# Two graph convolutions whose edge sums are split into slots of a known destination block and slots of any block

## The chip, the core and the metric

The kernel runs on one core of one Trainium2 chip. The metric is the device time of one execution in microseconds (us). TensorE (PE in the rows) multiplies matrices, VectorE (DVE), ScalarE (ACT) and GpSimd (POOL) work element by element, SyncE (SP) issues DMAs. A difference of about 0.5% is what a measurement of this kernel can tell from none.

## The reference

Four graph layers run one after the other over 3125 nodes of 16 features and 103125 edges, with a layer norm after each: a two-hop sum (L0), a sheaf layer (L1), two graph convolutions (L2) and an EGNN of four layers (L3). The change is in L2 alone:

```python
def gcn_conv(x, src, dst, W, b):
    n = x.shape[0]
    loop = jnp.arange(n, dtype=src.dtype)
    s = jnp.concatenate([src, loop])
    d = jnp.concatenate([dst, loop])
    deg = jax.ops.segment_sum(jnp.ones_like(d, dtype=x.dtype), d, num_segments=n)
    dinv = jnp.where(deg > 0, jax.lax.rsqrt(deg), 0.0)
    norm = dinv[s] * dinv[d]
    h = x @ W
    msg = h[s] * norm[:, None]
    out = jax.ops.segment_sum(msg, d, num_segments=n)
    return out + b
...
h = gcn_conv(x, src, dst, W1, b1)
h = jax.nn.relu(h)
out = gcn_conv(h, src, dst, W2, b2)
```

## The kernel before

The nodes lie in 25 blocks (`BLOCKS`) of 125 (`BN`). A first stage, `sort_edges`, puts every edge into a slot. A tile has 256 slots of one source block, in two halves (`SUBS`) of 128 slots, one per partition. Four tiles (`GROUP`) make a turn, 107 turns (`TURNS`) the whole. In each turn, tiles 0 and 2 are filled with chunks of 64 slots whose destination block is the same for all 64 (it stands in `dst_block_of_chunk`), tiles 1 and 3 with edges of any destination block. The EGNN stage makes use of that already; the convolutions before the change treat all four tiles alike.

`conv_edges` runs once for each convolution, and its engines run side by side, tied by semaphores. SP loads the one-hot matrix of the sources, 125 KB for two tiles, into one of the two halves of `one_hot_chunk` as soon as TensorE has used it (`load_chunks`). TensorE does two things for each tile. `fetch` (L1357) picks the scaled rows of the slots out of a node block, a table held as three bf16 parts of 16 columns, with three accumulating matmuls for each half of 128 slots. `sums` (L1365) adds the rows up by destination: the one-hot of the destination's place in its block (f32, 128 slots by 125) times the rows spread over all 25 blocks (f32, 400 columns). Between the two VectorE spreads the rows (L1398): 16 values times a one-hot of 25 blocks, 400 elements for each half tile. Once a turn VectorE makes that one-hot of the blocks (L1391, L1392). GpSimd makes the one-hot of the places (L1330, L1336). ScalarE has nothing to do.
## Time and profile before

| what | us |
|---|---|
| median of 3 runs (lowest, highest) | 9433.25 (9407.86, 9452.81) |
| the profiled execution | 9383.42 |
| its span | 9381.7 |
| sort_edges and first pass, about | 0 to 2540 |
| sheaf layer's edges, about | 2540 to 4270 |
| edges of convolution 1 | 4337 to 5025 |
| edges of convolution 2 | 5050 to 5739 |
| EGNN and read-out | 5740 to the end |

The busy time of an engine counts what lies between the start and the end of its instructions; a matmul's end is modelled, so a TensorE that shows no gap need not be at its limit. PEclk is the clock that was granted to TensorE, 1.00 for 2.4 GHz. In the timeline an entry merges like neighbours of one engine, and its length runs from the first one's start to the last one's end; what one more costs is seen from starts. Brackets give how long the engine was idle before and on whom it waited.

### The profile page before, as it was taken

To read this page: it belongs to the slowest core of one execution; us is meant where nothing else is said; L and a number is where in the kernel's file an instruction comes from. 1 tells how busy PE (TensorE), PEld (TensorE's weight loads), DVE (VectorE), ACT (ScalarE), POOL (GpSimd) and SP (SyncE) were. 2 spreads that over 40 slices of the span, in tenths; PEclk is the share of its full clock that TensorE was granted. 3 is DMA by queue.
4 is the path that set the end of the run, shared out by engine and by line. 5 is a ranking of instruction groups with operands and counts; after the bars stand their busy time and mean duration, and the time that the engine had idled before them with its cause. 6 is when DMAs were issued, how large, how long until landed. Compare 5 with 4: busy or idle time off the path is not lost. (4 is left out here: it accounts for less than half of the span.)

```text
span 9381.7 us, 243301 instructions
## 1 busy us (share of the span) xinstructions
PE 8316.4 (89%) x65462; PEld 6342.1 (68%) x65463; DVE 5535.2 (59%) x17195; ACT 2393.9 (26%) x6188; POOL 5517.4 (59%) x7162
## 2 busy tenths in 40 slices
PE   2666658888799999999999998999899989998998
PEld 1444447777577777775555555888688868887887
DVE  6555556666566667776776775444444444445444
ACT  3111112222234444441000001333233323332332
POOL 1777767777555556655776774555355535544553
PEclk9999999999877878989999998999899989999999
DMA  0000012222212112221111111333333323333333
GB/s 33 4 4 4 4 39 49 49 49 49 48 50 50 50 49 53 58 52 35 40 40 35 40 40 56 94 94 94 73 94 94 94 74 94 94 82 84 94 93 66
DMA packets 589241, 539.40 MB, mean 57 GB/s; under 512 B 126969, under 2 KB 546054, under 8 KB 588806
## 3 DMA queue, kind: packets, MB, share of 16 engines
q1 hardware_dynamic: 453030, 351.01, 12.5%
q0 software_dynamic: 136160, 187.82, 9.7%
q8 instruction: 18, 0.29, 0.0%
q14 instruction: 33, 0.27, 0.0%
HBM read 472.30 MB, written 66.12 MB: 57 GB/s over the span
## 5 line engine op out<-in xcount | busy, mean ns | idle before, releaser
L1595 POOL DMA_INDIRECT egnn_rows_gathered<-egnn_table_of_dst,egnn_index_buf x1712 | 1626.7, 950 | 756.6 <-issue 418.2
L1365 PE MATMUL conv_edges_sum_psum<-conv_edges_rows_by_block,nv_edges_one_hot_dst_low 128*125 128x400 f32 x3424 | 1361.9, 522 | 1.7 <-DVE conv_edges_rows_by_block L1398 1.7
L1678 PE MATMUL egnn_feature_psum<-egnn_edge_w,egnn_hidden 128*128 128x128 f32 x6848 | 1339.5, 277 | 0.0
L1682 PE MATMUL egnn_sum_psum<-egnn_one_hot_weighted,egnn_edge_features 128*128 128x125 f32 x6848 | 1311.2, 274 | 0.7 <-DVEq L1878 0.7
L1859 DVE TENSOR_TENSOR egnn_sums<-egnn_sums,egnn_sum_psum 128x125 f32 x1712 | 488.4, 285 | 1323.6 <-PE egnn_sum_psum L1682 1194.4
L1639 PE MATMUL egnn_hidden_psum<-egnn_one_hot_chunk,egnn_rows_of_src_parts 125*128 125x256 bf16 x5136 | 1213.8, 276 | 0.0
L1770 ACT ACTIVATE egnn_hidden<-egnn_hidden_psum,egnn_biases 128x512 f32<-128x512 f32 x856 | 588.1, 687 | 2362.0 <-PE egnn_feature_psum L1678 2260.0
L1398 DVE TENSOR_TENSOR conv_edges_rows_by_block<-conv_edges_row_psum,v_edges_one_hot_dst_high 128x400 f32<-128x400 f32 x1712 | 904.1, 570 | 357.7 <-PE conv_edges_row_psum L1357 311.4
L125 POOL DMA_INDIRECT heaf_edges_rows_gathered<-sheaf_table_of_dst,sheaf_edges_index_buf x856 | 871.5, 1018 | 377.7 <-issue 176.8
L1678 PEld LDWEIGHTS egnn_feature_psum<-egnn_edge_w,egnn_hidden 128*128 128x128 f32 x6848 | 1041.2, 192 | 38.7 <-issue 1.8
L1849 DVE TENSOR_SCALAR egnn_one_hot_weighted<-kept_iota,egnn_turn_records 128x125 f32<-128x125 f32 x3424 | 975.9, 359 | 141.9 <-DVE egnn_sums L1859 93.0
L1336 POOL TENSOR_SCALAR nv_edges_one_hot_dst_low<-kept_iota,conv_edges_dst_low 128x125 f32<-128x125 f32 x1712 | 996.0, 599 | 87.4 <-POOL conv_edges_dst_low L1330 87.4
L351 POOL DMA_INDIRECT slot_table<-sort_edges_record_buf,sort_edges_row_buf x806 | 819.6, 1017 | 386.4 <-issue 245.1
L1682 PEld LDWEIGHTS egnn_sum_psum<-egnn_one_hot_weighted,egnn_edge_features 128*128 128x128 f32 x6848 | 1034.9, 192 | 1.3 <-issue 1.3
L140 POOL DMA_INDIRECT first_pass_y_gathered<-y_table,first_pass_index_buf x856 | 814.5, 951 | 319.6 <-issue 233.3
L1041 PE MATMUL heaf_edges_node_sum_psum<-_edges_messages_by_block,af_edges_one_hot_dst_low 128*125 128x400 f32 x1712 | 983.5, 667 | 0.0
L1644 PE MATMUL egnn_hidden_psum<-egnn_one_hot_dst_chunk,egnn_rows_of_dst_parts 125*128 125x64 bf16 x10272 | 870.1, 193 | 0.0
L1644 PEld LDWEIGHTS egnn_hidden_psum<-egnn_one_hot_dst_chunk,egnn_rows_of_dst_parts 125*128 x10272 | 793.1, 100 | 37.7 <-issue 1.9
L1365 PEld LDWEIGHTS conv_edges_sum_psum<-conv_edges_rows_by_block,nv_edges_one_hot_dst_low 128*125 128x125 f32 x3424 | 574.0, 187 | 257.3 <-DVE conv_edges_rows_by_block L1398 2.8
L1589 POOL COPY egnn_index_buf<-kept_slot_records 128x4 int32 (+1 forms) x428 | 79.1, 185 | 1111.0 <-PE egnn_hidden_psum L1649 798.8
L1639 PEld LDWEIGHTS egnn_hidden_psum<-egnn_one_hot_chunk,egnn_rows_of_src_parts 125*128 x5136 | 469.1, 103 | 196.5 <-issue 196.5
L787 PE MATMUL first_pass_sum_psum<-first_pass_y_gathered,first_pass_one_hot_src 128*125 128x17 f32 x1712 | 432.8, 374 | 145.9 <-DMA first_pass_y_gathered<-y_table,first_pass_index_buf 144.5
(364 smaller groups left out, 14899.9 us busy)
## 6 DMA issues: line engine op xcount, KB each, us to landing
egnn_one_hot_chunk<-one_hot_src_T SPq DMA_DIRECT2D x856, 125.0 KB
conv_edges_one_hot_chunk<-one_hot_src_T SPq DMA_DIRECT2D x428, 125.0 KB
egnn_one_hot_dst_chunk<-one_hot_dst_T SPq DMA_DIRECT2D x856, 62.5 KB
egnn_attr_chunk<-attr_parts_T SPq DMA_DIRECT2D x856, 36.0 KB
egnn_rows_gathered<-egnn_table_of_dst,egnn_index_buf POOLq DMA_INDIRECT x1712
one_hot_src_T<-first_pass_one_hot_srcT SPq DMA_DIRECT2D x214, 125.0 KB
heaf_edges_one_hot_chunk<-one_hot_src_T SPq DMA_DIRECT2D x214, 125.0 KB
first_pass_y_gathered<-y_table,first_pass_index_buf POOLq DMA_INDIRECT x856, 2.4
```

Source lines behind the costliest of these rows:

```text
L125: gp.indirect_dma_start(rows[:, s, :], None, table, bass.IndirectOffsetOnAxis(ap=idx[:, s:s + 1], axis=0)).then_inc(gathered[u], 16)
L351: gp.indirect_dma_start(m.slots, bass.IndirectOffsetOnAxis(ap=row_buf[:, h, j:j + 1], axis=0), rec_buf[:, h, j, :], None).then_inc(scatter ...
L1041: last = nc.tensor.matmul(psD[0:BN, 0:BLOCKS * F], dlo[:, s, :], wide[:, s, :, :].rearrange("p b f -> p (b f)"), start=False, stop=False, ...
L1336: last = nc.gpsimd.tensor_scalar(dlo[:, s, :], m.iota[:, 0:BN], low[:, s:s + 1], None, ALU.is_equal)
L1365: last = nc.tensor.matmul(psD[0:BN, 0:BLOCKS * F], dlo[:, u * SUBS + s, :], wide[:, u * SUBS + s, :, :].rearrange("p b f -> p (b f)"), sta ...
L1398: last = nc.vector.tensor_tensor(wide[:, u * SUBS + s, :, :], psG[u % 2][:, s * F:(s + 1) * F].unsqueeze(1).to_broadcast([P, BLOCKS, F]), ...
L1595: gp.indirect_dma_start(q_got[b][:, u, s, :], None, m.tab3, bass.IndirectOffsetOnAxis(ap=idx[b][:, u, s:s + 1], axis=0))\
L1639: return nc.tensor.matmul(psZ[u][:, v * TILE:(v + 1) * TILE], flat(rows[:, bass.ds(blk[t], 1), k, :]), ohT[b][:, t * TILE:(t + 1) * TILE], ...
L1644: nc.tensor.matmul(psZ[u][:, c * GSZ:(c + 1) * GSZ], flat(rows_d[:, bass.ds(dblk[u * CPT + c], 1), k, :]), odT[b][:, u * TILE + c * GSZ:u ...
L1678: return nc.tensor.matmul(psY[u][:, s * HID:(s + 1) * HID], hid[:, u, s * P:(s + 1) * P], w_2[:, :], start=False, stop=(s == SUBW - 1), sk ...
L1682: return nc.tensor.matmul(psS[u][:, s // SUBS * BN:(s // SUBS + 1) * BN], ef[:, 2 * b + u, s, :], oh[:, 2 * b + u, s, :], start=(s % SUBS ...
L1849: last = nc.vector.tensor_scalar(oh[:, 2 * b + u, s, :], m.iota[:, 0:BN], r[:, W_REL:W_REL + 1], r[:, W_EW:W_EW + 1], ALU.is_equal, ALU.mult)
```

## The change

In `conv_edges` a step is no longer one tile, but a pair of tiles, one with known blocks and one mixed. `fetch` takes one matmul of 48 columns (the three parts side by side) for each 128 slots. For the mixed tile VectorE adds the three parts (`tensor_reduce`), spreads the sum over all 25 blocks as before, and TensorE sums with f32 matmuls of 400 columns. For the other tile VectorE writes the 48 values twice, once for each half of 64 slots, with the other half zeroed (bf16, `row_parts_by_chunk`); TensorE adds them with two bf16 matmuls of 48 columns for each 128 slots into the 64 columns of their block in a PSUM area of four banks. The block is picked by a register. ScalarE makes the one-hot of places for those slots: |iota - place|, then relu(1 - that). GpSimd makes it for the mixed half alone. The registers are loaded in the midst of `sums`, a turn ahead. At the end VectorE adds the three parts of the PSUM area to the result.

```diff
+    PARTS = 3 * F
+    ROOM = 64
...
+        psP = ctx.enter_context(nc.psum_tensor(f"{name}_sum_of_pairs_psum", [P, 4 * 512], F32))
...
-            load_chunks(nc, sp, m, ohT, chunk_in, fetched)
+            with sp.Fori(0, TURNS) as i:
+                for u in range(2):
+                    sp.wait_ge(fetched, i * 2 + (u + 1))
...
+            def fetch(i, u, b):
+
+                blk = bounded(regs[b][2 * u:2 * u + 2])
+                pe.wait_ge(spread_done, i * 2 + (u + 1))
+                pe.wait_ge(chunk_in[u], i * 16 + 16)
+                for v in range(2):
+                    for s in range(SUBS):
+                        c = ((u * 2 + v) * SUBS + s) * P
+                        q = v * SUBS + s
+                        last = nc.tensor.matmul(psG[u][:, q * PARTS:(q + 1) * PARTS], ohT[:, c:c + P],
+                                                m.rows2[:, bass.ds(blk[v], 1), :, :].rearrange("p o k f -> p (o k f)"),
+                                                start=True, stop=True)
+                last.then_inc(fetched, 1)
+
+            def sums(i, u, b, load=None):
+                pe.wait_ge(spread_done, i * 2 + (u + 1 + 2))
+                pe.wait_ge(hot_ready, i * 2 + (u + 1))
+                pe.wait_ge(own_ready, i * 2 + (u + 1 + 2))
+                dblk = bounded(dst_regs[b][u * CPT:(u + 1) * CPT])
                 for s in range(SUBS):
...
+                    nc.tensor.matmul(psD[0:BN, 0:BLOCKS * F], dlo[:, u, s, :],
+                                     wide[:, u, s, :, :].rearrange("p b f -> p (b f)"),
+                                     start=False, stop=False, skip_group_check=True)
+                    if s == 0 and load is not None:
+                        load_blocks(*load)
+                    for h in range(2):
+                        last = nc.tensor.matmul(of_pairs[:, bass.ds(dblk[2 * s + h], 1), 0:PARTS].rearrange("p o w -> p (o w)"),
+                                                own[:, u, s, :], parts[:, u, s, h, :], start=False, stop=False,
+                                                skip_group_check=True)
                 last.then_inc(summed, 1)
...
+            with pe.Fori(0, TURNS // 2) as k:
+                for j, b in ((1, 1), (2, 0)):
+                    i = k * 2 + j
+                    fetch(i, 0, b)
+                    sums(i - 1, 1, 1 - b)
+                    fetch(i, 1, b)
+                    sums(i, 0, b, (i + 1, 1 - b))
...
+                    act.wait_ge(own_ready, i * 2 + (u + 1))
+                    nc.scalar.copy(pure_low[:, u, :], m.meta[:, bass.ds(i * NS + u * 2 * SUBS, SUBS), W_DLO])\
+                        .then_inc(dist_ready, 1)
...
+                    for s in range(SUBS):
+                        last = nc.scalar.activation(dist[:, u, s, :], m.iota[:, 0:BN], ACT.Abs, bias=pure_low[:, u, s:s + 1],
+                                                    scale=-1.0)
...
+                    act.wait_ge(summed, i * 2 + (u + 1))
+                    nc.scalar.activation(own[:, u, :, :], dist[:, u, :, :], ACT.Relu, bias=1.0, scale=-1.0).then_inc(own_ready, 1)
...
+                dve.wait_ge(spread_done, i * 2 + 2)
+                nc.vector.tensor_copy(rec[:, :, :, :, :].rearrange("p u v s w -> p (u v s) w"),
+                                      m.meta[:, bass.ds(i * NS, NS), :]).then_inc(rec_ready, 1)
...
+                for u in range(2):
+                    dve.wait_ge(fetched, i * 2 + (u + 1 + 2))
+                    dve.wait_ge(summed, i * 2 + (u + 1))
+                    mixed = psG[u][:, SUBS * PARTS:2 * SUBS * PARTS].rearrange("p (s k f) -> p s f k", s=SUBS, k=3)
+                    nc.vector.tensor_reduce(whole[:, u, :, :], mixed, AX, ALU.add).then_inc(reduced, 1)
+                    for s in range(SUBS):
+                        nc.vector.tensor_tensor(parts[:, u, s, :, :],
+                                                psG[u][:, s * PARTS:(s + 1) * PARTS].unsqueeze(1).to_broadcast([P, 2, PARTS]),
+                                                halves[:, :].unsqueeze(2).to_broadcast([P, 2, PARTS]), ALU.mult)
+                    dve.wait_ge(reduced, i * 2 + (u + 1))
                     for s in range(SUBS):
                         last = nc.vector.tensor_tensor(
...
+                            wide[:, u, s, :, :],
+                            whole[:, u, s, :].unsqueeze(1).to_broadcast([P, BLOCKS, F]),
+                            dhi[:, u, s, :].unsqueeze(2).to_broadcast([P, BLOCKS, F]), ALU.mult)
                     last.then_inc(spread_done, 1)
...
+            for k in (2, 1, 0):
+                link(nc.vector.tensor_tensor(out[:, :, :], out[:, :, :], of_pairs[:, :, k * F:(k + 1) * F], ALU.add))
```

On TensorE, in the loop of `conv_edges`, a tile (a quarter of a turn) stands so before; L1357 is `fetch`, L1365 `sums`, and ISA or REGISTER_ALU rows are work of the sequencer on registers:

```order
L1351 REGISTER_ALU
L1357 ISA [waits conv1_edges_spread_done]
L1357 MATMUL conv_edges_row_psum<-kept_conv_scaled_parts,conv_edges_one_hot_chunk 128x16
L1357 ISA
L1357 MATMUL conv_edges_row_psum<-kept_conv_scaled_parts,conv_edges_one_hot_chunk 128x16
L1357 ISA
L1357 MATMUL conv_edges_row_psum<-kept_conv_scaled_parts,conv_edges_one_hot_chunk 128x16 x4
L1362 REGISTER_ALU
L1365 MATMUL conv_edges_sum_psum<-conv_edges_rows_by_block,conv_edges_one_hot_dst_low 125x400 [waits conv1_edges_hot_ready,conv1_edges_spread_done]
L1365 MATMUL conv_edges_sum_psum<-conv_edges_rows_by_block,conv_edges_one_hot_dst_low 125x400
```

After, the pair of tiles (half a turn) that ends a turn; L1382 is `fetch`, L1393 the f32 sum, L1399 the new bf16 sum:

```order
L1371 ISA [waits conv1_edges_own_ready,conv1_edges_hot_ready,conv1_edges_spread_done]
L1393 MATMUL conv_edges_sum_psum<-conv_edges_rows_by_block,conv_edges_one_hot_dst_low 125x400
L1367 ISA
L1367 TENSOR_LOAD kept_tile_block
L1368 ISA
L1368 TENSOR_LOAD kept_dst_block_of_chunk
L1399 ISA
L1399 MATMUL conv_edges_sum_of_pairs_psum<-onv_edges_row_parts_by_chunk,v_edges_one_hot_in_dst_block 125x48
L1399 ISA
L1399 MATMUL conv_edges_sum_of_pairs_psum<-onv_edges_row_parts_by_chunk,v_edges_one_hot_in_dst_block 125x48
L1393 MATMUL conv_edges_sum_psum<-conv_edges_rows_by_block,conv_edges_one_hot_dst_low 125x400
L1399 ISA
```

Six matmuls of `fetch` for one tile have become four for two tiles, the four f32 rows of 400 columns now serve two tiles, and two loads of registers stand between the first f32 matmul and the bf16 ones.

On VectorE, the head of a turn and its first step before:

```order
L1391 COPY conv_edges_dst_high<-kept_slot_records 128x8
L76 ISA
L1392 TENSOR_TENSOR conv_edges_one_hot_dst_high<-kept_iota,conv_edges_dst_high 128x200 [waits conv1_edges_step]
L76 REGISTER_ALU
L1395 ISA [waits conv1_edges_step]
L1396 REGISTER_ALU [waits conv1_edges_fetched]
L1398 TENSOR_TENSOR conv_edges_rows_by_block<-conv_edges_row_psum,conv_edges_one_hot_dst_high 128x400 [waits conv1_edges_summed]
L1398 TENSOR_TENSOR conv_edges_rows_by_block<-conv_edges_row_psum,conv_edges_one_hot_dst_high 128x400
```

and after:

```order
L1453 ISA [waits conv1_edges_spread_done]
L1453 COPY conv_edges_turn_records<-kept_slot_records 128x80
L1455 REGISTER_ALU
L1457 TENSOR_TENSOR conv_edges_one_hot_dst_high<-kept_iota,conv_edges_turn_records 128x100 [waits conv1_edges_rec_ready]
L76 REGISTER_ALU
L1461 REGISTER_ALU [waits conv1_edges_step]
L1462 REGISTER_ALU [waits conv1_edges_fetched]
L1464 TENSOR_REDUCE conv_edges_rows<-conv_edges_row_psum 128x32 [waits conv1_edges_summed]
L1466 TENSOR_TENSOR onv_edges_row_parts_by_chunk<-conv_edges_row_psum,conv_edges_half_masks 128x96 x2
L1471 TENSOR_TENSOR conv_edges_rows_by_block<-conv_edges_rows,conv_edges_one_hot_dst_high 128x400 [waits conv1_edges_reduced]
L1471 TENSOR_TENSOR conv_edges_rows_by_block<-conv_edges_rows,conv_edges_one_hot_dst_high 128x400
```

The step has three more instructions, all small, and serves two tiles. The copy at its head now waits for the last spreading of the turn before.

## Rows read from the trace of the kernel before

**Rows 1.** Windows by stage: busy us of each engine, PEclk, DMA share, GB/s.

```profile
2680.00:4220.00 1540.00, 1539.87 (x9367) 1126.28 (x9368) 1091.70 (x3656) 649.54 (x2438) 914.17 (x939) 0.83 0.20 52
...
4337.00:5025.00 688.00, 682.89 (x4280) 389.71 (x4281) 504.53 (x1070) 0.00 (x0) 537.96 (x1070) 0.99 0.13 40
5050.00:5739.00 689.00, 684.16 (x4282) 390.24 (x4282) 504.73 (x1071) 0.00 (x0) 538.06 (x1070) 0.99 0.13 40
```

**Rows 2.** Groups of first graph convolution, shapes apart, 4360 to 5020 us.

```profile
L1365 PE MATMUL conv_edges_sum_psum<-conv_edges_rows_by_block,nv_edges_one_hot_dst_low 128*125 128x400 f32 x1661 | 659.4, 521 | 0.0
L1336 POOL TENSOR_SCALAR nv_edges_one_hot_dst_low<-kept_iota,conv_edges_dst_low 128x125 f32<-128x125 f32 x830 | 482.8, 599 | 42.3 <-POOL conv_edges_dst_low L1330 42.3
L1398 DVE TENSOR_TENSOR conv_edges_rows_by_block<-conv_edges_row_psum,v_edges_one_hot_dst_high 128x400 f32<-128x400 f32 x831 | 439.0, 570 | 167.7 <-PE conv_edges_row_psum L1357 145.0 <-DVE v_edges_one_hot_dst_high L1392 22.7
...
L1330 POOL COPY conv_edges_dst_low<-kept_slot_records 128x4 f32 x208 | 39.0, 187 | 96.4 <-PE conv_edges_sum_psum L1365 96.4
```

**Rows 3.** Timeline of one turn (start us, us, engine, line, ...).

```profile
4604.11 0.16 DVE L1391 COPY conv_edges_dst_high<-kept_slot_records 128x8 f32 x1
4604.30 0.30 PE L1357 MATMUL conv_edges_row_psum<-kept_conv_scaled_parts,conv_edges_one_hot_chunk 125*128 x6
...
4604.31 0.42 DVE L1392 TENSOR_TENSOR v_edges_one_hot_dst_high<-kept_iota,conv_edges_dst_high 128x200 f32<-128x200 f32 x1
...
4604.45 1.59 PE L1365 MATMUL conv_edges_sum_psum<-conv_edges_rows_by_block,nv_edges_one_hot_dst_low 128*125 128x400 f32 x4
...
4604.95 1.06 DVE L1398 TENSOR_TENSOR conv_edges_rows_by_block<-conv_edges_row_psum,v_edges_one_hot_dst_high 128x400 f32<-128x400 f32 x2 [0.22 <-DVE v_edges_one_hot_dst_high L1392]
...
4610.48 0.20 DVE L1391 COPY conv_edges_dst_high<-kept_slot_records 128x8 f32 x1
```

**Rows 4.** Timeline of VectorE in the sheaf stage.

```profile
3000.31 0.57 DVE L1194 TENSOR_TENSOR _edges_messages_by_block<-f_edges_one_hot_dst_high,sheaf_edges_messages 128x400 f32<-128x400 f32 x1
3000.80 0.41 DVE L1157 TENSOR_REDUCE sheaf_edges_dots<-sheaf_edges_products 128x16 f32<-128x256 f32 x1
...
3003.36 0.49 DVE L1162 TENSOR_TENSOR eaf_edges_reflected_once<-sheaf_edges_x_src_dst,sheaf_edges_products 128x128 f32<-128x128 f32 x2
...
3009.86 0.20 DVE L1177 COPY sheaf_edges_turn_records<-kept_slot_records 128x80 f32 x1 [0.26 <-DVE sheaf_edges_messages L1174]
3010.10 0.37 DVE L1179 TENSOR_TENSOR f_edges_one_hot_dst_high<-kept_iota,sheaf_edges_turn_records 128x200 f32<-128x200 f32 x1
```

**Rows 5.** Timeline of TensorE in the EGNN stage.

```profile
7002.11 0.25 PE L1644 MATMUL egnn_hidden_psum<-egnn_one_hot_dst_chunk,egnn_rows_of_dst_parts 125*128 125x64 bf16 x3
7002.20 0.27 PE L1639 MATMUL egnn_hidden_psum<-egnn_one_hot_chunk,egnn_rows_of_src_parts 125*128 125x256 bf16 x1
```

**Rows 6.** TensorE's sequencer, lines 171 and 172 over the whole run.

```profile
L171 PEldq TENSOR_LOAD <-kept_tile_block x535: 328/333/791, 1305.0 to 5729.9; - x179
...
L172 PEldq FUSED_REGOPS  x535: 95/118/121, 1305.8 to 5730.3; - x179
```

**Rows 7.** One chunk's issue on SP, then windows of DMA traffic.

```profile
4603.19 0.26 SPq L1223 DMA_DIRECT2D conv_edges_one_hot_chunk<-one_hot_src_T  x1
...
4605.50:4606.00 0.50, 0.50 (x7) 0.22 (x6) 0.50 (x2) 0.00 (x0) 0.39 (x1) 1.00 0.05 16
4606.00:4606.50 0.50, 0.50 (x9) 0.35 (x7) 0.20 (x2) 0.00 (x0) 0.19 (x1) 1.00 0.00 0
```

**Rows 8.** Timeline of ScalarE in the sheaf stage.

```profile
3000.31 0.69 ACT L1095 ACTIVATE sheaf_edges_distance<-kept_iota,sheaf_edges_dst_low 128x125 f32<-128x125 f32 x2
3001.11 0.41 ACT L1099 ACTIVATE af_edges_one_hot_dst_low<-sheaf_edges_distance 128x250 f32<-128x250 f32 x1
```

**Rows 9.** Lines 1392 and 1336 over the whole run: duration min/median/max.

```profile
L1392 DVE TENSOR_TENSOR v_edges_one_hot_dst_high<-kept_iota,conv_edges_dst_high x214: 366/369/419, 4337.1 to 5731.1; 128x200 f32<-128x200 f32 x107
...
L1336 POOL TENSOR_SCALAR nv_edges_one_hot_dst_low<-kept_iota,conv_edges_dst_low x1712: 587/599/626, 4337.5 to 5735.2; 128x125 f32<-128x125 f32 x191
```

**Rows 10.** Timeline of TensorE where the first convolution's stage starts.

```profile
4343.49 3.03 PE L1365 MATMUL conv_edges_sum_psum<-conv_edges_rows_by_block,nv_edges_one_hot_dst_low 128*125 128x400 f32 x4 [0.86 <-DVE conv_edges_rows_by_block L1398]
```

More of the change, by code:

```diff
@@ L1339, in _ @@
+                    last.then_inc(hot_ready, 1)
         @block.tensor
         def _(pe):
[L1341 to L1342 removed]
+            pe.sem_inc(fetched, 2)
+            pe.sem_inc(summed, 2)
             pe.wait_ge(zeroed, 1)
[L1344 removed]
+            nc.tensor.matmul(psD[0:BN, 0:BLOCKS * F], zero[:, 0:BN], zero[:, 0:BLOCKS * F], start=True, stop=False,
@@ L1345, in _ @@
                              skip_group_check=True)
-            regs = [pe.alloc_register(f"{name}_block_of_tile{u}") for u in range(GROUP)]
-            def fetch(i, u, blk):
-                pe.wait_ge(spread_done, i * GROUP + (u + 1))
-                if u % 2 == 0:
-                    pe.wait_ge(chunk_in[u // 2], i * 16 + 16)
-                for s in range(SUBS):
-                    for k in range(3):
-                        c = (u * SUBS + s) * P
-                        last = nc.tensor.matmul(psG[u % 2][:, s * F:(s + 1) * F], ohT[:, c:c + P],
-                                                flat(m.rows2[:, bass.ds(blk, 1), k, :]), start=(k == 0), stop=(k == 2))
-                last.then_inc(fetched, 1)
@@ L1361, in sums @@
-            def sums(i, u):
-                pe.wait_ge(spread_done, i * GROUP + (u + 1 + 2))
-                pe.wait_ge(hot_ready, i * GROUP + (u + 1))
-                for s in range(SUBS):
-                    last = nc.tensor.matmul(psD[0:BN, 0:BLOCKS * F], dlo[:, u * SUBS + s, :],
-                                            wide[:, u * SUBS + s, :, :].rearrange("p b f -> p (b f)"),
-                                            start=False, stop=False, skip_group_check=True)
-                last.then_inc(summed, 1)
@@ L1370, in _ @@
-            blk = blocks_of(pe, m, 0, regs)
-            for u in range(GROUP):
-                fetch(0, u, blk[u])
-                if u:
-                    sums(0, u - 1)
-            with pe.Fori(1, TURNS) as i:
-                blk = blocks_of(pe, m, i, regs)
-                for u in range(GROUP):
-                    fetch(i, u, blk[u])
-                    sums(i if u else i - 1, (u - 1) % GROUP)
-            sums(TURNS - 1, GROUP - 1)
-            nc.tensor.matmul(psD[0:BN, 0:BLOCKS * F], zero[:, 0:BN], zero[:, :], start=False, stop=True,
-                             skip_group_check=True).then_inc(d_done, 1)
+            for q in range(4):
+                nc.tensor.matmul(psP[0:BN, q * 512:(q + 1) * 512], zero[:, 0:BN], zero[:, :], start=True, stop=False,
+                                 skip_group_check=True)
@@ new lines, in bounded @@
+            def bounded(rs):
+                return [pe.snap(r, min_val=0, max_val=BLOCKS - 1) for r in rs]
+            def fetch(i, u, b):
[10 more added lines that the diff above has]
+                last.then_inc(fetched, 1)
@@ new lines, in _ @@
+            load_blocks(0, 0)
+            fetch(0, 0, 0)
+            fetch(0, 1, 0)
+            sums(0, 0, 0, (1, 1))
+            with pe.Fori(0, TURNS // 2) as k:
[5 more added lines that the diff above has]
+                    sums(i, 0, b, (i + 1, 1 - b))
+            sums(TURNS - 1, 1, 0)
+            for q in range(4):
+                nc.tensor.matmul(psP[0:BN, q * 512:(q + 1) * 512], zero[:, 0:BN], zero[:, :], start=False, stop=True,
+                                 skip_group_check=True)
```

87 lines of the change are left out of this document (55 added, 32 removed).

## Prediction

> **What bounds the kernel now.** I read the windows by stage first. The edge sums of the two convolutions take 688 and 689 us, in which TensorE is busy for 683 and 684 us at a granted clock of 0.99, which is the 2.4 GHz level [rows 1]. VectorE and GpSimd have a fifth of the stage or more free. Busy is no proof for TensorE, so the groups come next: VectorE's spreading (L1398) waited 145 us for TensorE's rows, GpSimd 96 us for TensorE's sums, and no wait stands before the matmuls [rows 2]. TensorE sets the pace. The timeline then gives the period: the copy at the head of VectorE's turn starts at 4604.11 and again at 4610.48, so a turn of four tiles takes 6.37 us, 1.59 us a tile [rows 3]. A tile on TensorE is six small bf16 matmuls and the four rows of the two f32 sums [rows 3]. For a small bf16 matmul the EGNN stage has a price: three of 64 columns between 7002.11 and the next start at 7002.20, 0.03 us each [rows 5]. Six of them are 0.18, which leaves 1.41 us for the four f32 rows, 0.35 each.
>
> **TensorE after.** A step now serves two tiles: four matmuls of `fetch` with 48 columns, four f32 rows, four bf16 sums of 48 columns. The 48-column ones take 0.03 us by the 64-column rows [rows 5]. Step: 8 x 0.03 + 1.41 = 1.65 us; turn: 3.3 us. The mixed half's f32 sums stay as they were; half of all f32 work goes, and this is where the gain comes from. New on the sequencer are two loads of registers in the middle of one `sums` of each turn. A load took 0.333 us and taking up four registers 0.118 [rows 6]. Two loads with their addresses come to some 0.8 us, and the bf16 sums queue behind them, while the array has 0.70 us of f32 work to cover them. I take 0.2 us with the registers that are now bounded behind the wait. The load before stood where TensorE had a queue of work in front of it, and cost nothing that can be seen. TensorE's turn: 3.5 us. Bounds: 3.3, if the loads are covered, and 4.1, if nothing covers them.
>
> **VectorE after.** It was busy for 504.5 of 688 us [rows 1], 4.7 of the 6.37 us; its new turn has to be built from parts.
> - Cost of an instruction: back to back, 400 elements start the next one after 0.49 us (3000.31 to 3000.80) although they last 0.57, and two of 128 elements last 0.49 together; one lasts 0.29 by the 0.37 of 200 elements, so they start 0.20 apart [rows 4]. That is 1.07 ns an element; 96 elements are 0.17 us, and about 0.25 with their end.
> - A step: the reduction of 96 elements, two products of 96, two spreads of 400: 3 x 0.17 + 2 x 0.49 = 1.49 us. The wait on the reduction lies behind the two products and is covered by them (0.34 against 0.25).
> - The head of a turn: the copy of the records now waits for the end of the last spread. The sheaf stage has just that pattern, with 0.26 us idle, then a copy of 80 elements of 0.20, then 0.04 to the comparison [rows 4]. The comparison has 100 elements instead of 200; 0.37 less 0.11 is 0.26. Then 0.22 until the first instruction that waits for TensorE, as now [rows 3]. Head: 0.26 + 0.20 + 0.04 + 0.26 + 0.22 = 0.98 us.
> - Turn: 0.98 + 2 x 1.49 + 0.08 for the last one's end = 4.04 us.
>
> So VectorE becomes the bound, at 4.04 against 3.5 us. Its bounds: below, 3.5 us, TensorE's own; above, every instruction paid to its end, 0.98 + 2 x (3 x 0.25 + 2 x 0.57) = 4.76 us.
>
> **The ring between the two.** Buffers are two deep. From the end of a spread: 0.2 us until the sum starts, 1.73 with the registers, 0.12 for the next `fetch`, 1.53 and 0.12 for the other half's, 0.13 until VectorE sees it, then 1.57, 0.90 and 1.49 on VectorE until the same spread is done two turns later: 7.8 us for two turns, 3.9 each. That is so near to 4.04 that the two will at times wait for each other. I add 0.1 and take 4.15 us a turn.
>
> **What lies beside.** GpSimd makes half the one-hots: a step is 0.19 for the copy, 0.20 until the comparison and 2 x 0.58 (482.8 us over 830) = 1.55 us [rows 2], 3.1 a turn, with about 2.4 us between the sum that frees its buffer and the next one that reads it. ScalarE: two absolute values took 0.69 us and the relu 0.41 [rows 8]; with copy and waits some 1.6 us a step, 3.2 a turn, and only the relu waits for TensorE. Both are hidden under 4.15; were the cover gone, each would bound the turn at about 3.2, so they cost nothing. The chunk of 125 KB was issued at 4603.19, and its traffic ends in the window 4605.5 to 4606 [rows 7]: about 2.5 us. It is asked for when `fetch` has used the half and is needed a turn later, 4.15 us; 1.2 us remain. Two in flight share the engines, but even 0.8 us more is covered. In the first 4 us of the stage everything waits for the first chunk, so the zeroing of four more banks costs nothing. At the end, four matmuls of zeros (0.2 us each, estimated from the 0.35 of a 400-column f32 row) and three additions of 400 elements (0.57 + 0.04 [rows 4]) are on the path: 2.6 us, 5 us for both.
>
> **Sum.** Gain a turn: 6.37 - 4.15 = 2.22 us. For 106 turns twice (the first of each has its start): 471 us. 9383.4 - 471 + 5 = 8917 us for an execution like the profiled one. That one was 50 us below the median of the three runs (9433), so for a median I forecast 8965 us.
>
> **Rivals.**
> 1. *No overlap on VectorE* (chance 0.13). PSUM inputs, bf16 output or inputs broadcast in a new way could make it pay each instruction to its end: 4.76, with 0.1 for the ring 4.85 us, gain 322, 9115 us. Against it, L1398 reads PSUM and has two in 1.06 us with 0.57 each [rows 3, 2], so PSUM alone doesn't do it. The Trainium skill ("VectorE: DVE Perf Modes", the DRAIN you can't avoid) speaks for it: the next op does not start until the pipeline has emptied, unless it isn't held. The trace has starts before the end, so for equal start partitions the softer half of that page is what this kernel shows.
> 2. *TensorE and the ring set the pace* (0.10), since the head on VectorE is partly hidden: 3.6 us, gain 587, 8850 us.
> 3. *GpSimd and VectorE shut each other out* (0.04). Before, the large spread read its rows from PSUM; now both its inputs are in SBUF, as GpSimd's are. If they took turns, 4.04 + 4 x 0.58 = 6.37 us, no gain at all, 9440 us. Against it: L1392 has two SBUF inputs, runs while L1336 runs, and lasted 366 to 419 ns, L1336 587 to 626 [rows 9], so at most 0.05 us was lost on either side. In the sheaf stage, with no compare on GpSimd, the same shape took 0.37 [rows 4]. The Trainium skill ("GPSIMD Engine Reference", Specifications) says that the SBUF interfaces are shared, with contention where VectorE has two SBUF inputs; by the rows it is small, for an operation of this kind.
> 4. *TensorE's clock falls to the 1.2 GHz level* (0.03), which is the case on the other side. TensorE now waits for VectorE twice a turn, and the sheaf stage, where it works on many small matmuls, had a granted clock of 0.83 [rows 1]. At the start of the stage, after an idle stretch, four f32 rows took 3.03 us instead of 1.59 [rows 10, 3]. With the array's work doubled, a turn is 6.6 + 0.2 = 6.8 us: 212 x 0.43 + 5 = 96 us more, 9530 us. It decides only if the clock stays low for over nine tenths of the stage; with half of it the turn is 5.5 us and the kernel still faster. Against it: f32 work alone fills 2.8 of 4.15 us, and at the lower level TensorE would be busy all the time, as it was when the clock rose.
>
> **Numbers.** The forecast has 0.70, and its own range is a turn of 3.9 to 4.45 us, 8910 to 9030 us. With rivals 1 and 2 the range is 8840 to 9120. About 0.5% (47 us) is what a measurement can tell. Faster: 0.70 + 0.13 + 0.10 = 0.93; within 0.5%: rival 3, 0.04; slower: rival 4, 0.03.
>
> **What would show it.** Copies at the head of VectorE's turn 4.15 us apart (L1453); VectorE over 95% busy in the stage, with hardly a wait for TensorE before the reduction (L1464); TensorE with a wait for VectorE before the f32 sum (L1393), and a gap of 0.1 to 0.2 us behind the first f32 matmul of every second step; GpSimd's compare still 0.6 us; a stage of about 450 us. I am wrong if waits for TensorE stand before L1464 and the turn is over 4.5 us (then the ring or the sequencer was priced too low), if 96 elements take over 0.2 us from start to start, if the matmuls wait for `chunk_in`, or if PEclk is below 0.95.

## The result, and the profile after

The changed kernel takes 9188.44 us in the median of four runs (9135.24 to 9200.68), beside 9420.56 us for the kernel before on the same chip (9407.71 to 9452.81): ratio 0.9734, 95% interval 0.9692 to 0.9776. It is faster, as forecast, but by half as much, and outside the range (8910 to 9030) and also outside the wider one with the rivals (8840 to 9120). The profiled execution took 9135.24 us with a span of 9133.5. Of the runs below, the traced execution of e3b_both counts as a slow one (8974.54 us, the others 8836.53 to 8924.60), but the granted clock of its stage was 1.00 as in the other traces, and its turn is compared as it is.

The windows of the two stages after, to be read against [rows 1]: 575 and 563 us instead of 688 and 689. This is the first:

```profile
4320.00:4895.00 575.00, 465.61 (x2578) 254.72 (x2578) 411.19 (x1296) 265.00 (x856) 428.34 (x642) 0.99 0.16 48
```

No engine is full: TensorE is at 81%, GpSimd at 74%, VectorE at 72%. The clock is the 2.4 GHz level, so rival 4 is out. The copies at the head of VectorE's turn give the period, as in [rows 3]. This is the line of that copy over the first convolution (duration min/median/max in ns, then first and last start):

```profile
L1453 DVE COPY conv_edges_turn_records<-kept_slot_records x107: 202/286/289, 4323.5 to 4880.5; 128x80 f32 x107
```

(4880.5 - 4323.5) / 106 = 5.25 us a turn, where 4.15 was forecast. Before, the one turn of [rows 3] took 6.37 us, and the mean over the first convolution, from the same copies (4336.9 to 5017.7), is 6.42. The missing 1.10 us make 234 us over 212 turns, and the profiled execution is 218 us above the 8917 worked out for it; of the 16 us between the two, 11 are that difference of 0.05 us a turn before. The miss is in the turn, and the turn is what the experiments measure, in the first convolution of each trace; totals also hold the earlier stages, which moved by up to 90 us from run to run (this stage began at 4323 us here and at 4416 in another run).

The groups of the changed kernel, shapes apart, 4360 to 4880 us; the first one answers to the second of [rows 2]:

```profile
L1349 POOL TENSOR_SCALAR nv_edges_one_hot_dst_low<-kept_iota,conv_edges_dst_low 128x125 f32<-128x125 f32 x399 | 366.3, 928 | 40.7 <-POOL conv_edges_dst_low L1344 40.7
L1393 PE MATMUL conv_edges_sum_psum<-conv_edges_rows_by_block,nv_edges_one_hot_dst_low 128*125 128x400 f32 x797 | 360.5, 544 | 45.2 <-issue 25.8 <-ACT ges_one_hot_in_dst_block L1438 13.9
L1471 DVE TENSOR_TENSOR conv_edges_rows_by_block<-conv_edges_rows,v_edges_one_hot_dst_high 128x400 f32<-128x400 f32 x400 | 214.6, 578 | 0.0
...
L1464 DVE TENSOR_REDUCE conv_edges_rows<-conv_edges_row_psum 128x32 f32<-128x96 f32 x199 | 51.3, 258 | 122.9 <-PE conv_edges_row_psum L1382 122.9
```

Two things stand out. GpSimd's compare takes 928 ns instead of 599. And VectorE waits for TensorE before its reduction (L1464), 1.2 us a turn, while TensorE itself waits mostly for "issue", that is, its array is idle and the view names no other engine. The timeline of one turn shows both, and with its last two rows the heads of the next two turns:

```profile
4601.97 0.93 PE L1393 MATMUL conv_edges_sum_psum<-conv_edges_rows_by_block,nv_edges_one_hot_dst_low 128*125 128x400 f32 x2 [0.54 <-issue]
4601.98 1.05 DVE L1471 TENSOR_TENSOR conv_edges_rows_by_block<-conv_edges_rows,v_edges_one_hot_dst_high 128x400 f32<-128x400 f32 x2
4602.05 1.93 POOL L1349 TENSOR_SCALAR nv_edges_one_hot_dst_low<-kept_iota,conv_edges_dst_low 128x125 f32<-128x125 f32 x2 [0.20 <-POOL conv_edges_dst_low L1344]
...
4603.18 0.29 DVE L1453 COPY conv_edges_turn_records<-kept_slot_records 128x80 f32 x1 [0.15 <-DVE conv_edges_rows_by_block L1471]
4603.35 0.29 PEld L1399 LDWEIGHTS _edges_sum_of_pairs_psum<-edges_row_parts_by_chunk,ges_one_hot_in_dst_block 128*125 128x125 bf16 x2 [1.09 <-issue]
...
4603.59 0.92 PE L1393 MATMUL conv_edges_sum_psum<-conv_edges_rows_by_block,nv_edges_one_hot_dst_low 128*125 128x400 f32 x2
...
4605.03 0.26 DVE L1464 TENSOR_REDUCE conv_edges_rows<-conv_edges_row_psum 128x32 f32<-128x96 f32 x1 [1.16 <-PE conv_edges_row_psum L1382]
...
4608.91 0.29 DVE L1453 COPY conv_edges_turn_records<-kept_slot_records 128x80 f32 x1 [0.15 <-DVE conv_edges_rows_by_block L1471]
...
4613.66 0.29 DVE L1453 COPY conv_edges_turn_records<-kept_slot_records 128x80 f32 x1 [0.15 <-DVE conv_edges_rows_by_block L1471]
```

TensorE starts a half's sum at 4601.97, and its second f32 matmul comes at 4603.59, 1.62 us later. In the other half that distance is 0.86. In between the bf16 sums (L1399) had no weights for 1.09 us. What ran then is on the lines of TensorE's sequencer. The first two answer to [rows 6], the third is the branch at the end of TensorE's loop:

```profile
L1367 PEldq TENSOR_LOAD <-kept_tile_block x105: 331/335/338, 4340.9 to 4884.2; - x105
...
L1368 PEldq TENSOR_LOAD <-kept_dst_block_of_chunk x105: 586/588/593, 4341.4 to 4884.7; - x105
...
L1408 PEldq COMPARE_BRANCH  x52: 207/208/208, 4342.7 to 4875.5; - x52
```

The load of eight registers takes 0.588 us, not the 0.333 of four. With their address instructions (60 and 46 ns) the two are 1.03 us. The Trainium skill ("Perfetto Trace Analysis", Sequencer Loop) says that engine instructions are pushed into a queue while a control instruction is executed by the sequencer itself; the gap of 1.09 us agrees with it.

The turns are not alike. The three copies in the timeline are 5.73 and 4.75 us apart, and so it goes through both convolutions: turns of 4.75 and of 5.69 us (medians) alternate, and the mean is 5.25. The body of TensorE's loop has two turns, and the long one is the one in which the loop ends. From the last address instruction of the bf16 sums to the first instruction of the next `fetch` TensorE's sequencer takes 0.70 us there (counter, branch of 0.208, registers for the next round) and 0.24 in the other turn. In both kinds of turn the loads stand just ahead of that place.

### The profile page after: what moved, and what is told of

Read it like the earlier page. It is cut to its first block and busy times, and to the rows that moved or that the text cites. A ratio compares the mean times of both kernels' runs of the same rounds, so it can differ in the third digit from the quotient of the medians.

```text
span 9133.5 us, 239195 instructions
## 1 busy us (share of the span) xinstructions
PE 7867.2 (86%) x62054; PEld 6058.8 (66%) x62055; DVE 5342.9 (58%) x17635; ACT 2924.0 (32%) x7900; POOL 5301.5 (58%) x6306
## 5 line engine op out<-in xcount | busy, mean ns | idle before, releaser
L1393 PE MATMUL conv_edges_sum_psum<-conv_edges_rows_by_block,nv_edges_one_hot_dst_low 128*125 128x400 f32 x1712 | 778.0, 546 | 97.6 <-issue 54.4
L1349 POOL TENSOR_SCALAR nv_edges_one_hot_dst_low<-kept_iota,conv_edges_dst_low 128x125 f32<-128x125 f32 x856 | 782.4, 924 | 87.2 <-POOL conv_edges_dst_low L1344 87.2
L1039 PEld LDWEIGHTS heaf_edges_node_sum_psum<-af_edges_messages_to_src,sheaf_edges_one_hot_src 128*125 128x125 f32 x1712 | 382.5, 240 | 248.9 <-issue 158.0
L1399 PEld LDWEIGHTS _edges_sum_of_pairs_psum<-edges_row_parts_by_chunk,ges_one_hot_in_dst_block 128*125 128x125 bf16 x1712 | 231.0, 136 | 461.0 <-issue 365.3
```

Source lines behind the costliest of these rows:

```text
L1349: last = nc.gpsimd.tensor_scalar(dlo[:, u, s, :], m.iota[:, 0:BN], low[:, u, s:s + 1], None, ALU.is_equal)
L1393: nc.tensor.matmul(psD[0:BN, 0:BLOCKS * F], dlo[:, u, s, :], wide[:, u, s, :, :].rearrange("p b f -> p (b f)"), start=False, stop=False, s ...
```

## The experiments

Measured: the ratio to the kernel before with its interval, and the turn from the copies in the first convolution.

| run | edit | ratio | turn, us |
|---|---|---|---|
| changed kernel | | 0.9734 [0.9692, 0.9776] | 5.25 |
| e2_rows_in_psum | reduced rows in PSUM | 0.9644 [0.9623, 0.9666] | 4.80 |
| e1b_no_loads | no loads in the loop | 0.9652 [0.9606, 0.9697] | 4.77 |
| e3b_both | both | 0.9484 [0.942, 0.9547] | 4.11 |
| e4_loads_apart | one load behind each f32 sum | 0.9717 [0.9662, 0.9773] | 5.04 |
| e5_apart_psum | the same, rows in PSUM | 0.9623 [0.9571, 0.9674] | 4.74 |
| e7_loads_ahead | rows in PSUM, loads ahead of the waits | 0.9595 [0.9563, 0.9628] | 4.60 |
| e8_ahead_apart | the same, one ahead of each half's | 0.9603 [0.9581, 0.9625] | 4.57 |
| e9_four_hots | changed kernel, one-hots four deep | 0.9675 [0.965, 0.97] | 4.83 |
| e10_all | e8 and one-hots four deep | 0.9608 [0.9587, 0.9629] | 4.57 |
| e11_loads_twice | e8, meant with each load twice | 0.968 [0.9584, 0.9775] | 4.60 |
| e12_tensor_alone | no loads, VectorE relieved | 0.9562 [0.947, 0.9654] | 4.01 |
| e13_fixed_blocks | the same, fixed blocks | 0.9441 [0.9423, 0.946] | 3.90 |
| e14_fixed_blocks_vector | the same, VectorE's full work | 0.9454 [0.9416, 0.9492] | 3.98 |
| e15_third_load | e8 and one more load | 0.9695 [0.9679, 0.9711] | 5.00 |
| e6_before_sbuf_rows | kernel before, spread reads SBUF | 1.0308 [1.029, 1.0326] | 7.31 |

### The two suspects, each alone and together

```diff
-        whole = sb(nc, ctx, "rows", [P, 2, SUBS, F])
+        whole = ctx.enter_context(nc.psum_tensor(f"{name}_rows_psum", [P, 2, SUBS, F], F32))
```

> The reduced rows go to the free bank of PSUM instead of SBUF, so that the large spread has one input in SBUF. If two SBUF inputs are what slows GpSimd, its compare goes from 0.92 back to 0.60 us. Theory R: ring 2.6 + 2.05 = 4.65 us a turn, 9188 - 212 x 0.57 = 9067 us. Rival L: compare 0.60, turn still 5.2 us, 9188 us. Rival G: turn 4.2 us, 8970 us. If the compare stays at 0.9, the slowing has another cause and the time stays.

One place of one small tile is moved, and GpSimd's compare is back at its old pace. The same line over 4440 to 4860 us:

```profile
L1349 POOL TENSOR_SCALAR nv_edges_one_hot_dst_low<-kept_iota,conv_edges_dst_low x354: 597/599/602, 4439.5 to 4858.6; 128x125 f32<-128x125 f32 x177
```

The turn falls by 0.46 us. The reverse, on the kernel before:

```diff
+        still = sb(nc, ctx, "rows_standing", [P, F])
-                            psG[u % 2][:, s * F:(s + 1) * F].unsqueeze(1).to_broadcast([P, BLOCKS, F]),
+                            still[:, :].unsqueeze(1).to_broadcast([P, BLOCKS, F]),
```

> The kernel before, but the spread multiplies a standing tile of zeros in SBUF instead of the rows in PSUM: the sums come out without the edges. Theory (two SBUF inputs on VectorE slow GpSimd): GpSimd's compare goes from 0.60 to 0.9 us or more, its half turn from 3.2 to over 4.2 us, and it becomes the bound: turn 8 us, 9420 + 212 x 1.7 = 9780 us. Rival (the slowing in the changed kernel comes from its bf16 writes, its copy of the records or its PSUM traffic): compare 0.60 us, 9420 us.

It is 3.1% slower (9691 us, less than the 9780 expected); a turn takes 7.31 us in the first convolution and 8.11 in the second, instead of 6.42. Its compare and its spread in the first, as groups with their means:

```profile
L1337 POOL TENSOR_SCALAR nv_edges_one_hot_dst_low<-kept_iota,conv_edges_dst_low 128x125 f32<-128x125 f32 x465 | 382.4, 838 | 23.7 <-POOL conv_edges_dst_low L1331 23.7
...
L1400 DVE TENSOR_TENSOR conv_edges_rows_by_block<-conv_edges_rows_standing,v_edges_one_hot_dst_high 128x400 f32<-128x400 f32 x464 | 265.1, 610 | 127.5 <-PE conv_edges_row_psum L1358 127.5
```

So the slow compare comes from a large VectorE product with both inputs in SBUF, whatever else the kernel does. The loss is on GpSimd's side by far: 599 to 838 ns in the mean there (941 in the second convolution), 570 [rows 2] to 610 on VectorE. It takes a large product: in the changed kernel 88 compares ran beside the small comparison (L1457, two inputs in SBUF as well) and beside no product, and they took 0.593 us.

Now the loads. The registers keep the blocks of the first two turns:

```diff
-                    if s == 0 and load is not None:
-                        load_blocks(*load)
+            load_blocks(1, 1)        # once, ahead of the loop
```

> The changed kernel without the two loads of block numbers in the loop: both sets of registers are loaded once ahead of it and keep the blocks of the first two turns. Theory R (ring through GpSimd and the sum that holds the loads): 1.65 + 2.7 = 4.35 us a turn instead of 5.22, 9188 - 212 x 0.87 = 9004 us, with GpSimd's compare still at 0.9 us. Rival L (loads alone): 4.3 us too, so this run does not tell them apart, but both together do. Rival G (GpSimd alone): still 5.2 us, 9188 us.

> No loads in the loop and the reduced rows in PSUM. The rows in PSUM alone gave 9078 us. Theory R: ring 1.65 + 2.05 = 3.7 us, so VectorE's own turn of 4.0 to 4.2 us sets the pace: 9188 - 212 x 1.05 = 8965 us, the time predicted for the change, and VectorE waits less than 0.2 us a turn for TensorE. Rival L: no more than without the loads, 4.3 us, 8990 us, with VectorE waiting. Rival G: no more than with the rows in PSUM, 9078 us.

Each alone is worth 0.46 to 0.48 us, both together 1.14. I had expected 4.35 from the loads alone; with slow compares left, the turn stayed at 4.77. The 4.11 of both is what was forecast for the kernel, 4.15. At this point I read that as the price of VectorE confirmed. That was too early, as e12 shows below.

The single turns say where the loads cost. The two kinds of turn have these medians: 4.75 and 5.69 us in the changed kernel, 4.75 and 4.70 without loads, 4.22 and 5.30 with rows in PSUM, 3.94 and 4.15 with both edits. With slow compares the loads cost nothing in one turn of two, and 1.0 us in the other. The loop's end is in all four kernels, and where there are no loads it makes no turn much longer. What shows is a load with the loop's end next to it on the sequencer. That is read from the traces: no run moves the loop's end or gives the loop more turns, so it isn't shown as the cause.

### Where a load stands

```diff
                     if load is not None:
+                        if s == 0: pe.load(regs[b2], ...)        # four registers
+                        else:      pe.load(dst_regs[b2], ...)    # eight registers
```

> The changed kernel with all its work; the load of the four tile blocks (0.395 us with its address) stays behind the first f32 matmul of the half, the load of the eight chunk blocks (0.634 us) goes behind the second one. Each then has 0.70 us of f32 work to hide under. Theory R: half-sum of 1.7 us, ring 1.7 + 2.7 = 4.4 us a turn, 9188 - 212 x 0.8 = 9018 us. Rival (a load costs its time wherever it stands, as it also holds up the waits behind it): turn stays above 5.0 us, 9150 us or more.

> All the work done, loads apart and reduced rows in PSUM. Theory R: ring 1.7 + 2.05 = 3.75 us, VectorE's turn of 4.1 us sets the pace, 9188 - 212 x 1.05 = 8965 us, as without any loads. Rival (a load costs its time wherever it stands): 9078 us, as with the rows in PSUM alone.

Each load now has the 0.76 us of an f32 matmul in front of it to hide under, and the gain is 0.21 and 0.06 us; in e4 all of it is in the turn with the loop's end, 5.27 instead of 5.69. The theory that cover was all they lacked is false. Then ahead of the waits, where TensorE has the least to do:

```diff
             def sums(i, u, b, load=None):
+                if load is not None:
+                    load_blocks(*load)      # e7; e8: four registers in one half, eight in the other
                 pe.wait_ge(spread_done, i * 2 + (u + 1 + 2))
```

> Rows in PSUM as in e2 (turn 4.80 us), and both loads of registers moved from behind the first f32 sum to the head of the same step, ahead of its three waits. Theory A (the sequencer has no lead at that place: what stands ahead of the waits is as much in series as what stands behind them, and here the array has only the four matmuls of fetch to cover it): turn 4.8 us or a little more, up to 5.1, median 9080 to 9140 us. Theory B (the step's waits for VectorE are real idle time of the sequencer, into which 1 us of loads fits): turn 4.2 to 4.4 us, median 8940 to 8990 us.

> As e7, but one load ahead of the waits of each half's sums: the four-register load (0.34 us) for the first half, the eight-register one (0.59 us) for the second. Theory A (no lead): the loads still cost what they last, turn 4.7 to 4.9 us, as with the loads apart and behind the f32 sums (4.74). Theory B (idle time ahead of each wait, half the load in each): turn 4.15 to 4.3 us, VectorE's own 4.11, median 8920 to 8970 us.

4.60 and 4.57 us: between the two theories. Ahead of the waits a load does better than behind the f32 sum (by 0.20 us against e2), and yet 0.46 us of the 0.92 still show over e3b. In e8 the eight-register load comes behind the loop's end in every second turn, and again the turns differ, 3.99 and 5.05 us. To price one load by itself I repeated them:

> As e8 (rows in PSUM, one load ahead of the waits of each half's sums, turn 4.57 us), but each load is made twice, so 0.92 us of loads and some 0.1 of the address work more a turn. Theory S (the turn is the sum of what TensorE and its sequencer do one after another; without loads it is about 3.65 us, which VectorE's 4.11 hid in the run with no loads): the whole 1.0 us shows, turn 5.5 to 5.6 us, median about 9230 us. Rival H (half of a load is covered by array work wherever it stands, as 4.11 to 4.57 could also be read): turn 5.0 to 5.1 us, median about 9130 us.

The turn, 4.60, answers nothing, for the trace has the load of eight registers once a turn: 22 in 96 us.

```profile
L1395 PEldq TENSOR_LOAD <-kept_dst_block_of_chunk x22: 588/591/593, 4603.9 to 4699.3; - x22
```

The repeated load was not in the program that ran, and this run is e8 again. The next one uses what it loads:

```diff
                         pe.load(dst_regs[b2], ...)
+                        pe.load(more[b2], ...)      # the same eight values
-                dblk = bounded(dst_regs[b][u * CPT:(u + 1) * CPT])
+                dblk = bounded([(dst_regs, more)[c % 2][b][u * CPT + c] for c in range(CPT)])
```

> As e8 (turn 4.57 us), but ahead of the same waits the eight registers of the next turn's chunk blocks are loaded twice, into two sets, of which the sums use one register of each in turn, so that neither load can be dropped (in e11 the trace shows each repeated load once only: that kernel was e8 again). Theory S (what stands on the sequencer is in series with everything, so a load costs its time and its address work): 0.59 + 0.1 = 0.7 us more, turn 5.25 us, about 9170 us. Rival H (half of it is covered, as from 4.1 to 4.57 for 0.92 us of loads): 0.35 us more, turn 4.9 us. Rival N (the loads are in idle time and the 4.57 is something else): 4.6 us.

Here the trace has both loads, 85 of each in 420 us. The turn is 5.00 us: a further load of 0.59 us costs 0.43 in the mean. With its address instruction it is 0.63 us, and two thirds of that show: none of the theories. By kind of turn it is 4.66 and 5.23 us instead of 3.99 and 5.05.

### Does contention act through the late one-hots?

```diff
-        dlo = sb(nc, ctx, "one_hot_dst_low", [P, 2, SUBS, BN])
+        dlo = sb(nc, ctx, "one_hot_dst_low", [P, 4, SUBS, BN])
-                    gp.wait_ge(summed, i * 2 + (u + 1))
+                    gp.wait_ge(summed, i * 2 + (u - 1))
```

> The changed kernel with its loads and its rows in SBUF as they are; only GpSimd's one-hots lie four deep, so that its step waits for the sum of the turn before and not of the half before: the contention stays (compare about 0.9 us) but should no longer be in the ring. Theory R (the change's 5.26 us a turn is a ring: sum with the loads 2.6 us, then GpSimd's step at its slowed pace 2.7 us): GpSimd's step leaves the ring, the turn falls to about 4.8 us, like e2's, median 9070 to 9110 us. Rival (contention costs by slowing VectorE itself or through the memory, not through the one-hots being late): turn stays 5.1 to 5.3 us, median 9160 to 9200 us.

> Rows in PSUM, loads apart and ahead of the waits as in e8, one-hots four deep. If theory B holds and GpSimd's latency is a part of what is left: turn 4.05 to 4.15 us, the bound by VectorE, median 8900 to 8950 us, the fastest of all with every part of the work done. If theory A holds: turn 4.5 to 4.7 us, median 9000 to 9060 us, since with GpSimd's step out of the ring TensorE's own sequence (3.3 us of array work, or 3.0 of issue, and 1.0 of loads, in series) is what is left.

The contention is still there (the compare's mean is 920 ns):

```profile
L1351 POOL TENSOR_SCALAR nv_edges_one_hot_dst_low<-kept_iota,conv_edges_dst_low 128x125 f32<-128x125 f32 x351 | 319.0, 920 | 35.4 <-POOL conv_edges_dst_low L1347 35.4
```

But it costs next to nothing any more: 4.83 us, where the run without contention had 4.80. With two buffers GpSimd's step (0.19 + 0.20 + 2 x 0.93 = 2.2 us) has to fit between the sum that frees a buffer and the one that reads it. So a ring through GpSimd was what made the slow compares count; without loads it holds every turn at 4.75 or 4.70 us (e1b), and in the changed kernel the short turns are the same 4.75. Where the compares are fast, four buffers bring nothing (e10 against e8).

### What TensorE and VectorE take by themselves

> No loads in the loop (registers keep the blocks of the first turns), rows in PSUM, one-hots four deep, and VectorE writes only the first of each half's two spread buffers (the other holds zeros), which takes about 0.5 us twice from its turn: VectorE 3.1 us. What is left is TensorE's own turn, which the forecast put at 3.3 us. Theory S: 3.65 us (4.57 less the 0.92 of loads), median about 8840 us. Rival H: 4.0 to 4.1 us as with VectorE's full work, median about 8910 us. If the forecast's price of TensorE is right: 3.3 to 3.4 us, median about 8770 us.

> As e12 (VectorE relieved, rows in PSUM, one-hots four deep, no loads; turn 4.01 us), but the small bf16 matmuls take fixed blocks instead of blocks from registers: every product of a turn goes to the same blocks, and the instructions that bound a register and add it to an address are gone from TensorE's sequencer. Theory Q (the sequencer's own instructions, some 0.1 us each, hold TensorE at 4.0 us): the turn falls to the array's 2 x 1.79 = 3.6 us or a little over (up to 3.7), median 40 to 90 us under e12's. Rival P (the array itself, or a ring with GpSimd and ScalarE, sets 4.0 us): turn 3.95 to 4.05, no change.

> As e13, but VectorE does its full work. If theory Q holds, VectorE is now the slowest alone, and the turn shows its own price, which the forecast put at 4.04 us: turn 4.0 to 4.1. If VectorE was priced too high (its idle time in e3b was some 0.3 us of 4.11): 3.8 us. Under rival P: 4.1 as in e3b.

```diff
-                    for s in range(SUBS):       # the spreads; e12, e13
+                    for s in range(1):
-  of_pairs[:, bass.ds(dblk[2 * s + h], 1), 0:PARTS]            # e13, e14; the same for rows2 in fetch
+  of_pairs[:, 2 * s + h:2 * s + h + 1, 0:PARTS]
```

e12 took 1.0 us of 4.0 from VectorE, and the turn fell by 0.10 only. So 4.11 was not VectorE's bound alone. e13 takes the register work out too: 3.90, so theory Q (3.6) is false for the most part. The timeline of TensorE in e13 shows its steps:

```profile
4600.59 0.26 PE L1389 MATMUL conv_edges_row_psum<-kept_conv_scaled_parts,conv_edges_one_hot_chunk 125*128 125x48 bf16 x4
4600.81 0.91 PE L1399 MATMUL conv_edges_sum_psum<-conv_edges_rows_by_block,nv_edges_one_hot_dst_low 128*125 128x400 f32 x2
4601.55 0.24 PE L1403 MATMUL _edges_sum_of_pairs_psum<-edges_row_parts_by_chunk,ges_one_hot_in_dst_block 128*125 128x48 bf16 x2
4601.64 0.92 PE L1399 MATMUL conv_edges_sum_psum<-conv_edges_rows_by_block,nv_edges_one_hot_dst_low 128*125 128x400 f32 x2
...
4602.47 0.26 PE L1389 MATMUL conv_edges_row_psum<-kept_conv_scaled_parts,conv_edges_one_hot_chunk 125*128 125x48 bf16 x4
4602.57 0.92 PE L1399 MATMUL conv_edges_sum_psum<-conv_edges_rows_by_block,nv_edges_one_hot_dst_low 128*125 128x400 f32 x2
```

From start to start a pair of f32 matmuls takes 0.75, two bf16 sums 0.09, four of `fetch` 0.10: a step without a pause is 2 x 0.84 + 0.10 = 1.76 to 1.78 us, not 1.65, and a turn 3.56. And four matmuls of `fetch` and the f32 sum lie 0.22 apart at 4600.59, 0.10 at 4602.47: there are pauses of 0.1 to 0.2 us between steps, which bring the mean to 1.95.

The pauses stand where the sequencer waits for the one-hot chunk. The view of the waits has little of it (the numbers are us in all, times, the longest), as TensorE's array still has work when its sequencer waits:

```profile
PE conv_edges_row_psum L1389 <- DMA conv_edges_one_hot_chunk<-one_hot_src_T: 0.6, 3, 0.2
```

The semaphore's own events in the trace of e13 say more. The last part of a chunk lands at 4600.45, the sequencer's wait (L1384) is over at 4600.48 and the weights of `fetch` come at 4600.56. SP issues the next chunk into that half at 4601.01, it lands at 4604.20, and `fetch` starts at 4604.31. Between 4450 and 4780 us the wait for the chunk of one half of the turn ended within 45 ns of the landing in every one of 86 turns, and the wait for that of the other half in 55% of them. From issue to last landing such a chunk took 3.24 us in the mean. The same shares are 100% and 76% in e12, 100% and 12% in e14, 99% and 52% in e3b, but none in the changed kernel, where the chunk of that half landed 0.86 us (median, 0.08 at the least) before the wait for it. So e13's 3.90 us contains another ring, `fetch`, issue, transfer and `fetch` again, and isn't TensorE's own turn; without loads and register work that lies between 3.56 and 3.90. Nor is e12's 4.01 its own. No run takes the transfer out, so how much of the 4.01 and of the 4.11 is the transfer and how much TensorE's register work stays open.

e14 gives VectorE its work back: 3.98 us. The reduction waited 1.0 us for TensorE in 300 us, so this is VectorE's own turn:

```profile
L1456 DVE COPY conv_edges_turn_records<-kept_slot_records x107: 201/202/208, 4388.8 to 4810.4; 128x80 f32 x107
```

## Why the prediction was right in its direction and wrong in its size

- *The gain comes from half of the f32 work on TensorE.* Right: no part of it came back as clock, DMA or end cost. The three additions at the end took 1.78 us.
- *VectorE: 4.04 us a turn, head 0.98, step 1.49.* Right, 3.98 in e14. Rival 1 (no overlap, 4.76) is false: reduction and products of 96 elements lie about 0.17 apart and spreads 0.49, as priced.
- *TensorE's loads: 0.2 us of a turn of 3.5, at most 4.1.* This step failed. The loads are worth 0.48 us a turn with slow compares (e1b) and 0.69 with fast ones (4.80 in e2, 4.11 in e3b), and 4.80 is over the upper bound too. A load of eight registers was priced as one of four (0.333 for 0.588); by the prediction's own rows the two loads with their addresses were 2 x (0.333 + 0.118) = 0.90 us and not 0.8; and I let 0.70 us of array work cover them down to 0.2. The loop's end, 0.46 us more on the sequencer right behind the loads in every second turn, has no place in the sum. e4 shows that cover alone does little, e15 that two thirds of a load appear in the turn.
- *GpSimd: step 1.55 us, hidden.* This step failed as well, and it weighs the same: 2.2 us in the change, since the compare went from 0.60 to 0.93. It is worth 0.46 us a turn with the loads (e2) and 0.66 without them (4.77 to 4.11).
- *The array: step 1.65, turn 3.3.* Too small, but not what the time hung on: 1.78 and 3.56 without a pause, since four f32 rows take 1.50 us instead of 1.41 and eight small matmuls 0.28 instead of 0.24 (e13).
- *The ring: 7.8 us for two turns.* It left GpSimd out, as a step that was hidden. e1b and e9 show that a ring through GpSimd holds the turn at 4.7 us or more, loads or no loads.
- *The chunk: about 2.5 us, 1.2 us remain.* By the landings it is 3.0 us from issue to last landing, before and after; [rows 7] show when the traffic ended, and the last landing comes behind it. In the changed kernel 0.86 us remained in the median, and no wait ended on a landing; at a turn of 4.11 (e3b) nearly every wait of one half did.
- *Rival 3 (GpSimd and VectorE shut each other out).* I gave its price as no gain at all, and its chance as 0.04. The mechanism is real, the price was wrong: from 4602.05 the two compares took 1.93 us instead of 1.18, while VectorE ran two products of 0.49 us beside them, so GpSimd lost 0.75 us of 0.98 shared; over the stage it is 0.63 of the time shared with products. The evidence against it, [rows 9], was weak: L1392 is one instruction of 0.37 us a turn, whose share in the compares' time is small, and every large product of the convolutions before read PSUM. The Trainium skill ("GPSIMD Engine Reference", Specifications) names two SBUF inputs of VectorE as the case of contention. e2 and e6 agree with it, and the sentence deserved an upper bound in the sum, not a rival beside it.
- *Rival 2 (TensorE and the ring set the pace, 3.6 us).* Not borne out: with VectorE's full work no run came below 3.98 us a turn.

In sum, from 5.25 us: rows in PSUM -0.46 (4.80), loads ahead of the waits -0.20 to -0.23 (4.57), no loads -0.46 (4.11), which is where the forecast was. That 4.11 met the forecast of 4.15 is in part luck: VectorE alone is 3.98 (e14), but with VectorE relieved the turn was still 4.01 (e12), held by TensorE's side, chunk transfer included, to which the forecast gave 3.5.

The best version that does all the work is e7 or e8, which can't be told apart (nor can e10, which adds buffers to e8): 0.9595 and 0.9603 of the time before, a further 1.4% under the changed kernel's 0.9734. Its two edits are the reduced rows in a free PSUM bank and the loads at the head of `sums`.

## What to carry to other kernels

Before an input of VectorE is moved from PSUM to SBUF, look at what GpSimd does at that time, and ask how late its product may come before someone waits. When a change halves an engine's array work, price its sequencer anew: waits, address work and loads of registers that were hidden under the old work stand in the new turn. And after a test that lands on the forecast number, relieve the engine that you believe in: only e12 showed that something else stood beside it. Then look at what the sequencer's waits ended on before you name that something: the view of the array's waits had 0.6 us of the DMA, where every turn waited for it. Look at single turns too, as a mean of 5.25 us hid turns of 4.75 and 5.69.

## What the runs showed of the hardware that I had not expected

- Loading four registers takes TensorE's sequencer 0.335 us, eight 0.588 us: 63 ns for each more. A further load of eight costs 0.43 us a turn (e15).
- The end of TensorE's loop takes its sequencer 0.46 us more than the step from one turn to the next inside the body (0.70 against 0.24 us; the branch itself 0.208).
- A VectorE product of 400 elements with both inputs in SBUF slows a GpSimd compare beside it from 0.60 to 0.93 us in the mean, at most 1.42, while it loses 0.01 to 0.04 us itself (0.563 in e2, 0.578 in the changed kernel; 0.570 before, 0.610 in e6). One input in PSUM ends this (599 ns). Small instructions of VectorE beside a compare lose: the copy of 80 elements went from 0.20 to 0.29 us, the comparison of 100 from 0.26 to 0.36, and the compare beside them kept its 0.593 us.
- A chunk of 125 KB took 3.0 us from issue to last landing before the change and after, and 3.2 to 3.3 in e13, with a turn of 3.90 us.
- A second load of the same values into the same registers did not reach the trace (e11); into registers of its own that are used, it did (e15).
